# Layer 1 of a two-layer graph network: three written-out engine orders, two PSUM banks for the last up-projections, and registers loaded one group ahead

**Profiler page.** One profiled execution on the slowest core, in us unless ns is written; L12 is line 12 of the kernel. 1 busy time (PEld: TensorE's weight loads), 2 busy tenths in 40 slices (PEclk: granted clock), 3 DMA queues, 4 the chain that ended last, 5 costly groups with the idle time before them and its releaser, 6 DMA issues.

```text
span 1278.9 us, 22172 instructions
## 1 busy us (share of the span) xinstructions
PE 1059.5 (83%) x5367; PEld 790.0 (62%) x5367; DVE 882.7 (69%) x2351; ACT 566.2 (44%) x1525; POOL 856.9 (67%) x885
## 2 busy tenths in 40 slices
PE   0259787787787878784678999999999999999996
PEld 0147555454454555452456888878878888788875
DVE  7718644445444454433778999999999999999962
ACT  3101111111111111113366777777777777777672
POOL 2477777777777777764777677677677677677600
PEclk9779888888878888887689999999999999999999
DMA  8383554545545454446877777877877877887600
GB/s 253 112 220 111 150 171 138 158 138 150 151 139 156 133 157 144 145 146 215 272 213 227 226 237 236 253 230 237 244 236 232 242 244 230 238 250 226 202 24 21
DMA packets 119134, 240.01 MB, mean 188 GB/s; under 512 B 22290, under 2 KB 69043, under 8 KB 119016
## 3 DMA queue, kind: packets, MB, share of 16 engines
q0 software_dynamic: 53504, 164.28, 43.9%
q1 hardware_dynamic: 65512, 74.31, 18.5%
HBM read 213.32 MB, written 25.19 MB: 186 GB/s over the span
## 4 chain that ended last, share of the span: by engine, by line
PE 64%; DMA 14%; POOL 8%; DVE 5%; issue 5%; ACT 2%; SPq 0%; DVEq 0%; ACTq 0%
PE ps L1638 16%; DMA gather_region<-h_tab,src_e 12%; PE ps L1433 11%; PE ps L1572 10%; PE ps L1683 7%; PE ps L1697 7%; POOL gather_region L524 5%; POOL gather_region L554 3%; PE ps L1461 2%; PE ps L1468 2%; PE ps L1662 2%; PE ps L1694 1%; DMA wide_region<-in_L_gnn_Wq 1%; DVE wide_region L960 1%; PE ps L1423 1%
## 5 line engine op out<-in xcount | busy, mean ns | idle before, releaser
L554 POOL DMA_INDIRECT gather_region<-kv_tab,src_e x416 | 432.5, 1040 | 164.0 <-issue 106.7
L524 POOL DMA_INDIRECT gather_region<-h_tab,src_e x416 | 398.7, 958 | 144.5 <-issue 88.3
L1433 PE MATMUL ps<-gather_region,wide_region 128*128 128x256 f32 x832 | 269.2, 471 | 92.8 <-DMA gather_region<-h_tab,src_e 92.1
L1433 PEld LDWEIGHTS ps<-gather_region,wide_region 128*128 128x128 f32 x832 | 184.2, 235 | 171.8 <-issue 145.2
L1638 PE MATMUL ps<-wide_region,slot_region 128*128 128x264 f32 x832 | 219.0, 403 | 3.9 <-issue 2.8
L1572 PE MATMUL ps<-final_region,slot_region 128*128 x1248 | 174.8, 283 | 28.8 <-DMA final_region<-q_tab 13.1
L1638 PEld LDWEIGHTS ps<-wide_region,slot_region 128*128 128x128 f32 x832 | 152.4, 195 | 32.6 <-issue 10.4
L1572 PEld LDWEIGHTS ps<-final_region,slot_region 128*128 128x128 bf16 x1248 | 120.8, 100 | 66.3 <-issue 39.9
L1133 DVE TENSOR_TENSOR wide_region<-gather_region,ps 128x512 f32<-128x512 f32 x208 | 138.9, 681 | 21.8 <-PE ps L1572 14.0
L1140 DVE TENSOR_REDUCE logits<-wide_region 128x16 f32<-128x512 f32 x208 | 134.4, 666 | 0.9
L664 ACT ACTIVATE wide_region<-iota_j,loc_e 128x128 f32<-128x128 f32 x416 | 132.0, 390 | 0.0
(11 more groups left out here) (293 smaller groups left out, 1206.6 us busy)
## 6 DMA issues: line engine op xcount, KB each, us to landing
final_region<-q_tab SPq DMA_DIRECT2D x78, 192.0 KB, 3.6
final_region<-loc_lin SPq DMA_DIRECT2D x104, 128.0 KB, 5.0
gather_region<-h_tab,src_e POOLq DMA_INDIRECT x416, 2.8
gather_region<-kv_tab,src_e POOLq DMA_INDIRECT x416, 4.3
ux_tab<-slot_region SPq DMA_DIRECT2D x25, 256.0 KB, 2.8
slot_region<-ux_tab SPq DMA_DIRECT2D x25, 256.0 KB, 4.8
kv_tab<-slot_region SPq DMA_DIRECT2D x25, 224.0 KB
q_tab<-slot_region SPq DMA_DIRECT2D x25, 192.0 KB, 2.9
```

Source lines behind the costliest of these rows:

```text
L524: pool.indirect_dma_start(G0[:, par * CT + j, :], None, h0_tab, bass.IndirectOffsetOnAxis(src_e[:, t:t + 1], 0)).then_inc(landed[(par * CT ...
L554: pool.indirect_dma_start(KV[:, par * CT + j, :], None, kv_tab, bass.IndirectOffsetOnAxis(src_e[:, t:t + 1], 0)).then_inc(landed[(par * CT ...
L1433: mm(one(sums_a(par), r[t]), A0[:, par, j, :], G0[:, par * CT + j, :], start=False, stop=True, skip_group_check=True).then_inc(S["l0_mm"], 1)
```

**Timings so far.**

- median of 3 runs: 1285.08 us (1282.97 to 1287.78)
- profiled execution, its own time: 1280.7 us
- its span in the profile: 1278.9 us
- PE busy: 1059.5 us, 83%
- DVE busy: 882.7 us, 69%
- POOL busy: 856.9 us, 67%
- ACT busy: 566.2 us, 44%

**Reference program.**

```python
h = relu(layernorm(x));  x = x + segment_sum((h @ W)[src] * w, dst) + b        # layer 0
h = relu(layernorm(x))                                                          # layer 1
q, k, v = h @ Wq + bq, h @ Wk + bk, h @ Wv + bv
logits = sum(q[dst] * k[src], -1) / sqrt(32)          # per edge and head
alpha  = segment_softmax(logits, dst)
sa = (segment_sum(v[src] * alpha, dst) + h @ Wskip + bskip) @ Wo + bo
y  = layernorm(h + sa, g1, be1)
x  = x + layernorm(y + relu(y @ W1 + b1) @ W2 + b2, g2, be2)
```

**Modification.** The loops over `c` of PE, DVE and ACT are each replaced by three orders: a loop over the first six steps, a loop over the middle twenty (`c` = 5 to 24), and the end written out call by call. PE now loads the roles of the next group of queries behind the last pair of this group, and those of the next group of sums behind tile 1 of this group, into two sets of registers used in turn. For the last three slots (`k >= LATE`) the up-projection's halves go to banks 0 and 1 in place of bank 7. POOL calls `attention` two gathers later in its chunk. The orders of PE in the middle, with the end's last calls, are shown; those of DVE and ACT are permuted in the same manner.

```diff
+    LATE = NC - 3
...
-                        if j == 1:
+                        if j == 3:
                             attention(c - 4)
...
+                b_up = bank(half) if k >= LATE else bank(7)
                 for m in range(4 * half, 4 * half + 4):
-                    last = A_(F1[:, m, :], bank(7)[:, m % 4 * P:(m % 4 + 1) * P], ACT.Relu, bias=b1n[:, m:m + 1])
+                    last = A_(F1[:, m, :], b_up[:, m % 4 * P:(m % 4 + 1) * P], ACT.Relu, bias=b1n[:, m:m + 1])
...
                 if u % 2 == 0:
-                    role_of[:] = roles(CT * c + 4 * k)
                     pe.wait_ge(S["ot_ready"], G4 * c + k + 1)
...
-                    rows = one(QB[:, par], role_of[e])
+                    rows = one(QB[:, par], role_of[k % 2][e])
...
+                if u % 2:
+                    roles_ahead(role_of, early_regs, G4 * c + k + 1)
+
+            def roles_ahead(table, regs, G):
+                if G < G4 * C:
+                    pe.load(regs[G % 2], ROLE[0:1, 4 * G:4 * G + 4])
+                    table[G % 2] = [pe.snap(r, min_val=0, max_val=2) for r in regs[G % 2]]
...
                 if t == 0:
-                    sum_role[:] = roles_late(CT * c + j)
...
+                if t == 1:
+                    roles_ahead(sum_role, late_regs, G + 1)
...
-                if half == 0:
+                b_up = bank(7)
+                if k >= LATE:
+                    b_up = bank(half)
+                    pe.wait_ge(S["prod_done"], CT // 2 * C)
+                    ge(pe, S["f_relu"], 2 * (k - 1) + half + 1)
+                elif half == 0:
                     ge(pe, S["f_out"], k)
...
                     pe.wait_ge(S["f_relu"], 2 * (k + 1))
+                    if k >= LATE:
+                        pe.wait_ge(S["f_out"], k)
...
+            for c in range(5, C - 1):
                 carry(c - 1)
-                up(c - 4, 1)
-                attention_across(c - 3)
-                logits_across(c)
+                queries(c, 7)
+                queries(c + 1, 0)
                 sums(c - 1, 0)
                 sums(c - 1, 1)
                 sums(c - 1, 2)
                 sums(c - 1, 3)
+                attention_across(c - 3)
+                logits_across(c)
+                up(c - 4, 1)
                 to_heads(c, 0)
+                output(c - 3)
                 queries(c + 1, 1)
+                queries(c + 1, 2)
+                to_tiles(c, 0)
                 sums(c - 1, 4)
-                output(c - 3)
-                to_tiles(c, 0)
-                down(c - 4, 0)
-                to_heads(c, 1)
                 sums(c - 1, 5)
                 sums(c - 1, 6)
                 sums(c - 1, 7)
-                sums(c - 1, 8)
+                queries(c + 1, 3)
+                to_heads(c, 1)
+                down(c - 4, 0)
                 to_tiles(c, 1)
-                queries(c + 1, 2)
-                queries(c + 1, 3)
                 down(c - 4, 1)
                 max_by_edge(c)
                 queries(c + 1, 4)
-                queries(c + 1, 5)
+                sums(c - 1, 8)
                 sums(c - 1, 9)
...
                 sums(c - 1, 15)
+                norm_across(c - 3)
+                queries(c + 1, 5)
                 queries(c + 1, 6)
                 up(c - 3, 0)
...
+            up(NC - 2, 0)
+            up(NC - 2, 1)
+            attention_across(NC - 1)
+            output(NC - 1)
+            down(NC - 2, 0)
+            down(NC - 2, 1)
+            norm_across(NC - 1)
+            up(NC - 1, 0)
+            up(NC - 1, 1)
+            down(NC - 1, 0)
+            down(NC - 1, 1)
```

More of the change, by code:

```diff
@@ L760, in _ @@
                 act.wait_ge(kv_st[par], 32 * len(range(par, NC, 2)))
-            for c in range(-1, C + 5):
+            for c in range(-1, 5):
                 if c == 0:
@@ L765, in _ @@
                         act.wait_ge(ux_st[par], 16 * len(range(par, NC, 2)))
+                edge_to_node(c - 2, 2)
                 denominators(c - 2, 2)
-                edge_to_node(c - 2, 2)
+                edge_to_node(c - 2, 3)
+                deviation2(c - 5)
+                node_to_edge(c, 3)
+                norm1_scale(c - 4)
+                denominators(c - 2, 3)
+                exps(c - 1)
+                denominators(c - 1, 0)
+                norm1(c - 4)
+                carry_exp(c - 1)
@@ new lines, in _ @@
+                norm1_across(c - 4)
+                node_to_edge(c + 1, 0)
+                relus(c - 4, 0)
+                edge_to_node(c - 1, 0)
+                factors(c - 1)
+                zero_b(c - 1)
+                node_to_edge(c + 1, 1)
+                attention_across(c - 3)
+                edge_to_node(c - 1, 1)
+                relus(c - 5, 1)
+                denominators(c - 1, 1)
+                node_to_edge(c + 1, 2)
+            for c in range(5, C - 1):
+                relus(c - 5, 1)
+                edge_to_node(c - 2, 2)
+                norm1_scale(c - 4)
+                denominators(c - 2, 2)
+                node_to_edge(c, 3)
+                carry_exp(c - 1)
+                edge_to_node(c - 2, 3)
+                norm1(c - 4)
@@ L768, in _ @@
                 denominators(c - 2, 3)
[L769 to L772, removed]
+                exps(c - 1)
                 deviation2(c - 5)
-                exps(c - 1)
+                edge_to_node(c - 1, 0)
+                norm1_across(c - 4)
                 node_to_edge(c + 1, 0)
                 denominators(c - 1, 0)
-                norm1_across(c - 4)
-                edge_to_node(c - 1, 0)
@@ L779, in _ @@
-                carry_exp(c - 1)
-                relus(c - 4, 0)
                 zero_b(c - 1)
                 factors(c - 1)
+                relus(c - 4, 0)
                 edge_to_node(c - 1, 1)
                 attention_across(c - 3)
+                node_to_edge(c + 1, 1)
                 denominators(c - 1, 1)
-                relus(c - 4, 1)
-                node_to_edge(c + 1, 1)
                 node_to_edge(c + 1, 2)
+            relus(NC - 5, 1)
+            edge_to_node(C - 3, 2)
@@ new lines, in _ @@
+            norm1_scale(NC - 4)
+            node_to_edge(C - 1, 3)
+            denominators(C - 3, 2)
+            carry_exp(C - 2)
+            edge_to_node(C - 3, 3)
+            norm1(NC - 4)
+            denominators(C - 3, 3)
+            exps(C - 2)
+            deviation2(NC - 5)
+            denominators(C - 2, 0)
+            edge_to_node(C - 2, 0)
+            norm1_across(NC - 4)
+            edge_to_node(C - 2, 1)
+            zero_b(C - 2)
+            relus(NC - 4, 0)
+            denominators(C - 2, 1)
@@ new lines, in _ @@
+            factors(C - 2)
+            denominators(C - 2, 2)
+            edge_to_node(C - 2, 2)
+            attention_across(NC - 3)
+            denominators(C - 2, 3)
+            relus(NC - 4, 1)
+            edge_to_node(C - 2, 3)
+            norm1_scale(NC - 3)
+            norm1(NC - 3)
+            edge_to_node(C - 1, 0)
+            norm1_across(NC - 3)
+            carry_exp(C - 1)
+            exps(C - 1)
+            zero_b(C - 1)
+            denominators(C - 1, 0)
+            denominators(C - 1, 1)
@@ new lines, in _ @@
+            edge_to_node(C - 1, 1)
+            relus(NC - 3, 1)
+            deviation2(NC - 4)
+            attention_across(NC - 2)
+            relus(NC - 3, 0)
+            edge_to_node(C - 1, 2)
+            norm1_scale(NC - 2)
+            denominators(C - 1, 2)
+            denominators(C - 1, 3)
+            factors(C - 1)
+            norm1(NC - 2)
+            edge_to_node(C - 1, 3)
+            norm1_across(NC - 2)
+            deviation2(NC - 3)
+            relus(NC - 2, 0)
+            attention_across(NC - 1)
@@ L790, in _ @@
+            relus(NC - 2, 1)
+            norm1_scale(NC - 1)
+            norm1(NC - 1)
+            norm1_across(NC - 1)
+            relus(NC - 1, 0)
+            deviation2(NC - 2)
+            relus(NC - 1, 1)
+            deviation2(NC - 1)
         @block.vector
@@ L1334, in _ @@
             dve.wait_ge(S["masks_ready"], 1)
-            for c in range(-1, C + 5):
+            for c in range(-1, 5):
+                products(c, 2)
+                carry_diff(c - 1)
                 backward(c - 1)
-                products(c, 2)
+                logits(c, 2)
                 products(c, 3)
-                logits(c, 2)
-                carry_diff(c - 1)
+                minus_max(c - 1)
                 minus_mean(c - 4)
-                minus_max(c - 1)
-                stats2(c - 5)
@@ L1344, in _ @@
                 logits(c, 3)
                 products(c, 4)
-                norm2(c - 5)
                 rows(c - 1, 0)
                 logits(c, 4)
+                rows(c - 1, 1)
+                add_b(c - 2, 0)
+                carry_diag(c - 1)
+                products(c, 5)
+                add_b(c - 2, 1)
+                products(c, 6)
+                add_b(c - 2, 2)
+                logits(c, 5)
```

(247 more changed lines are left out.)

**Estimate beforehand.** The prediction took PE to set the time in the middle steps, leaving only gaps to win. Middle, first steps and end gave 4 + 4 + 4 = 12 us, so 1273 us, between 1257 and 1288.

**After the run.** Run time went down by 1.2%.

The changed kernel takes 1269.69 us (median of 4 runs, 1267.95 to 1270.14) against 1285.07 us before: a ratio of 0.9882, 95% interval 0.9859 to 0.9906, so about 15 us faster. The profiled execution took 1267.95 us with a span of 1266.1 us. Busy times hardly moved: PE 1056.9 us, DVE 877.5 us, ACT 567.0 us, POOL 856.6 us.

A forecast was written before the change was run, and what follows sets the result against it.

The forecast's parts named there:

- the middle term: Middle twenty steps: up to 8 us from the sums' load, half given back for the queries' load, 4 us kept.
- In the middle only gaps can be won: Middle steps: PE, busy 98.63 of 100 us, sets the time; a new order removes no matmul, so only gaps can go.
- Role loads explain gaps: Middle steps: role loads can explain 13.2 us before queries and 8.7 us before sums, 0.6 and 0.4 us a step.
- The sums' load now runs two matmuls ahead: Middle steps: the sums' load gap of 0.4 us a step should mostly go, up to 8 us over twenty steps.
- the queries' load is no further ahead than before: Middle steps, where query pairs stand next to each other: half of the gain is given back for this, 4 us kept.
- Query pairs set next to each other pay a gap for their load: Middle steps: two new neighbours among the query pairs; in the slower case each costs 0.5 us a step.
- First steps: First steps: PE and DVE, busy about 58 of 90 us, wait for each other; less in the order wins 4 us.
- End: Last up-projection: two banks remove two waits of 1.32 us and part of one of 1.76 us; 4 us taken.
- The way to a slower kernel: Middle steps: new query neighbours and DVE, 93% busy, as second limit cost 20 us, giving 1293 us; chance of slower 0.15.

**Why the prediction was right, and which steps of it were not.**

The forecast was 1273 us (1257 to 1288), as a sum of 4 us each from the middle steps, the first steps and the end. It came out at 1269.69 us. In the profiles the three terms were 5.6, 7.3 and 0.65 us, so the sum held partly by luck: two terms were too small, one was too large, and the middle term came out near its size for another reason than the one given.

The main cause of the gain is twofold. In the first four steps of layer 1 the new order gives DVE's short scans and ends to PE earlier: 94.82 us became 87.54 us, and the kernel before with that order alone got 89.93 us (1279.89 us as a whole, against 1283.73 us beside it). In the middle twenty steps PE's idle time went from 7.8 to 2.1 us, and the steps from 486.66 to 481.10 us. Order and loads act on different waits there. From 680 to 1200 us PE waited, by what the profile calls "issue", 6.1 us in front of the queries and 2.3 us in front of the sums before the change. With the new orders and the old loads the wait in front of the queries was gone, but 19.9 us stood in front of the sums, and the kernel took 1292.38 us. With the sums' loads moved ahead as well this was 0.2 us, and the kernel took 1270.05 us; moving the queries' loads too added nothing that shows (0.5 us, 1269.69 us). With both loads ahead in the old orders the kernel took 1284.01 us, no faster than the kernel before beside it (1283.73 us). So the new order needs the sums' loads ahead. Whether these loads need the new order is not shown: the old orders with the sums' loads alone moved ahead were not run.

- *In the middle only gaps can be won, since PE is 98.6% busy.* Right: time gained and idle time gained agree, 5.6 and 5.7 us.
- *Role loads explain gaps of 13.2 us before the queries and 8.7 us before the sums, 1.0 us a step together.* Wrong as a cost: these are idle times of the weight loads, most of them beside running matmuls. PE's own waits there were 6.1 and 2.3 us, and with 98.63 us of 100 us busy it had only 0.33 us a step to lose.
- *The sums' load now runs two matmuls ahead and its gap of 0.4 us a step goes; the queries' load is no further ahead than before, so nothing is won there.* The forecast size was near, the step was wrong. What went is mainly the wait in front of the queries, 6.1 us, and the order took it away; the sums' load ahead took away a wait that the new order itself had made. The two parts are not addends: a step of 24.33 us became 24.06 us with order and loads together, but 24.52 us with the loads alone and 25.18 us with the orders alone.
- *Query pairs set next to each other pay a gap for their load.* Wrong. Two such pairs run as twelve matmuls in 1.47 us, with no gap. What pays is a second load too soon after the first: 0.70 us in front of the first sums when the loads of queries and sums stood one pair (0.65 us of PE's work) apart, 0.16 us when the sums' load was moved.
- *First steps: 4 us from waits of PE and DVE for each other.* The mechanism was right, the term too small: 7.3 us, of which the order alone gave 4.9 us. PE's wait for DVE's scan ends there fell from 6.6 us to 2.1 us, its whole idle time from 18.3 us to 13.4 us (94.82 less 76.49 us busy, 87.54 less 74.14 us busy). The other 2.4 us are busy time of nearly the same number of matmuls, and this scatters between profiles: 74.8 us with the loads ahead in the old orders, 77.4 us in the new orders with only the queries' loads ahead. So they are not shown to belong to the change.
- *End: two banks take away waits worth 4 us.* The waits did go: 1.76 and 1.32 us became 0.47 us, and the up-projection ran as one. But the term as booked was wrong, 0.65 us, because only the banks were read and not the order of calls around them: the last norm of slot NC-4 came after four multiplications of 1.2 us on DVE, its buffer came free late, and the input of slot NC-2 was waited for, 4.76 us. PE stood idle for 2.11 us, and sixteen matmuls behind it took 5.45 us in place of 3.73 us, at a lower granted clock. A wait of 1.25 us for ACT in front of other sums is new as well. With that norm moved ahead the end shortened by 3.5 us, from 81.09 to 77.59 us.
- *The way to a slower kernel was DVE as a second limit.* It did not come about: DVE stayed at 93% of the middle stretch.

What stays open: why the pair of queries across two chunks has a gap of 0.29 us in the kernel before (0.38 us with the loads ahead in the old orders), and hardly any in the new order (1.65 against 1.47 us for twelve matmuls), with a load between them each time. Since the wait in front of the queries was the larger part of what the middle won, the reason for that part is not shown; that more matmuls were queued ahead of it is an argument. The two banks were not tried without the new end, nor POOL's later call of `attention` by itself.

**What to carry to other kernels.**

Price a gap by the idle time of the engine that sets the time, not by that of the weight loads beside it. In this kernel a register load cost nothing as long as PE had queued work; look for two loads with little work between them, and judge a move of loads and an order of calls together, since each alone can be worthless or worse. When the last iterations are written out, follow every buffer that the moved calls release: an early gain at one wait can come back as a DMA wait two calls on. Cut both traces at one instruction per iteration, so that a total is split by stage before reasons are sought.

**What the runs showed of the hardware.**

A role load costs PE's stream about half a microsecond when nothing covers it: from the first matmul of pair 7 to the first of the sums it took 2.36 us with two loads between them (1025.78 to 1028.14) and 1.81 us with one (1010.05 to 1011.86). Pairs 5 and 6, with a load between them and sixteen matmuls of the sums ahead, took 1.31 us from their first matmul to the next call's. The profile puts such a gap down to "issue". The Trainium skill, "Perfetto Trace Analysis", section "Sequencer Loop", says that the sequencer pushes engine instructions into a queue but executes control instructions itself; this trace agrees, as the gap of 0.70 us moved with the load, and matmuls queued ahead hid the others.

PE's clock can turn a short idle into a longer loss. Behind 2.11 us of idle time at the end the granted clock averaged 0.74 over 5 us; it was 0.50 from 1238 to 1240 us, that is 1.2 in place of 2.4 GHz, and the matmuls there cost 1.7 us more (5.45 against 3.73 us), nearly as much as the wait. This does not follow every time: with the new orders and the old loads PE was idle for 2.24 us at the same place, the granted clock stayed at 1.00, and the sixteen matmuls took 3.82 us.
